# One transformer layer over a 2048-node graph, on one core: another order of work where the projections hand over to the attention loop

### Which function is being tuned?

```python
h = relu(layernorm(x))                      # x: 2048 x 256
hs, ht = layer_norm(h), layer_norm(h_target)   # with scale and bias, masked by nodemask
q = (ht @ Wq + bq).reshape(T, H, HD) / sqrt(HD)   # H = 8 heads, HD = 32
k = (hs @ Wk + bk).reshape(S, H, HD)
v = (hs @ Wv + bv).reshape(S, H, HD)
logits = where(adj != 0, einsum('thd,shd->hts', q, k), -1e30)
ctx = einsum('hts,shd->thd', softmax(logits), v).reshape(T, D)
ht = layer_norm(ht + where(mask, ctx @ Wo + bo, 0))
out = x + ht + gelu(ht @ W1) @ W2
```

### What does the change do?

Several things move. The sync engine waits, right after it has stored the first queries, until that store has landed, and loads the first head's queries of the first pair into a piece of the last keys' place (q0); before, it loaded them into qst after stacking all keys but the last quarters. The last quarter of the last group's keys is stacked after the scores that read q0. Unit 1's scores and unit 0's turns are put among the last projections on TensorE, VectorE and ScalarE. VectorE makes the first mask after shift(5) and not before it. The next pair's mask is loaded ahead of the last query store, and converted from step 6 on and not 5. The PSUM places of turns and products are exchanged in the loop, and with them the banks of the two feed-forward products.

```diff
+        q0 = kst[:, H - 1, (NG - 1) * GT:(NG - 1) * GT + PAIR]
...
-            return places[(u + (1, 0, 0, 1)[m]) % 2]
+            if n == 0:
+                return places[(0, 0, 1, 0)[m]]
+            return places[(n + (0, 1, 1, 0)[m]) % 2]
 
         def product_place(u):
-            return places[u % 2]
+            return places[(u + 1) % 2]
...
             store_queries(0)
+            for r, n in enumerate(stored_until(DC)):
+                wait(sp, s_parts[r], 16 * n)
+            for quad in range(4):
+                sp.dma_start(q0[HD * quad:HD * (quad + 1), :].bitcast(F32),
+                             parts_scr[QUADRANTS[quad], 0:HD, 0:PAIR]).then_inc(s_q0, 16)
             for k in SOURCES[:-1]:
                 stack_keys(k)
             stack_last(0)
+            stack_last(1)
 
             for g in range(0, NG, 2):
                 sp.wait_ge(s_kst[g], 16 * 3 * HG)
             sp.wait_ge(s_own, HG * (NG - 1))
-            for r, n in enumerate(stored_until(DC)):
-                wait(sp, s_parts[r], 16 * n)
-            load_queries(sp, 0, 0, slice(0, 1), s_q0)
-            stack_last(1)
             load_queries(sp, 0, 0, slice(1, H))
             stack_last(2)
+            for k in range(LAST_SOURCE + 1, len(STEPS) - 1):
+                store_queries(k)
+            sp.wait_ge(s_qk, UCH)
             stack_last(3)
-            for k in range(LAST_SOURCE + 1, len(STEPS)):
-                store_queries(k)
+            for r in range(FR):
+                sp.wait_ge(s_parts[r], 16 * stored_until(DC * NG)[r])
+            load_adj(sp, 1, s_adj1)
+            store_queries(len(STEPS) - 1)
...
             sp.wait_ge(s_own, HG * NG)
-
-            load_adj(sp, 1, s_adj1)
             load_queries(sp, 1, 1)
...
@@ GpSimd
-            stack_own(LAST_SOURCE, len(STEPS), (1, 2, 3))
+            stack_own(LAST_SOURCE, len(STEPS), (1, 2))
...
+                    if isinstance(i, int) and i == 0 and t == 1:
+                        pool.wait_ge(s_qk, UCH)
+                        pool.wait_ge(s_nm, 2)
+                        stack_own(LAST_SOURCE, len(STEPS), (3,))
...
@@ ScalarE
             high(7, 0)
+            copy_full(0, 0, 1)
+            exps(0, 1)
             high(7, 1)
-            for w in range(1, BU):
+            copy_full(0, 0, 2)
+            exps(0, ROWS)
+            for j in (5, 6, 7):
+                copy_full(0, 0, j)
+            for w in range(2, BU):
                 step(0, w, True, False)
...
@@ VectorE
+            shift(5)
             dve.wait_ge(s_adj0, 16)
             m0 = mask[:, 0, :, :].rearrange("p a n -> p (a n)")
             dve.tensor_scalar(m0, m0.bitcast(I32), 0.0, NEG, ALU.is_equal, ALU.mult).then_inc(s_m0, 1)
-            shift(5)
...
             low(6, (1,))
-            low(7)
-            for w in range(1, BU):
+            copy_full(0, 0, 0)
+            low(7, (0,))
+            masked_min(0, UCH)
+            masked_min(0, UCH + 1)
+            low(7, (1,))
+            copy_full(0, 0, 3)
+            masked_min(0, UCH + 2)
+            copy_full(0, 0, 4)
+            masked_min(0, UCH + 3)
+            for w in range(2, BU):
                 step(0, w, True, False)
...
@@ TensorE
             project(7, 0)
+            turn_probs(0, 0, 0)
+            pe.wait_ge(s_qst[0], 64)
+            keys_ready(1)
+            scores(0, UCH)
             project(7, 1)
-            pe.wait_ge(s_qst[0], 64)
+            scores(0, UCH + 1)
+            turn_probs(0, 0, 1)
+            scores(0, UCH + 2)
+            scores(0, UCH + 3)
+            turn_probs(0, 0, 2)
+            turn_probs(0, 0, 3)
             pe.wait_ge(s_psel, 1)
-            for w in range(1, BU):
+            for w in range(2, BU):
                 step(0, w, True, False)
```

More of the change, by code:

```diff
@@ L319, in wait, with turn_place, turned_bank @@
             eng.wait_ge(s, value)
-        def turn_place(u, m):
-            return places[(u + (1, 0, 0, 1)[m]) % 2]
+        def turn_place(n, m):
+            if n == 0:
+                return places[(0, 0, 1, 0)[m]]
+            return places[(n + (0, 1, 1, 0)[m]) % 2]
         def product_place(u):
-            return places[u % 2]
-        def turned_bank(u, j):
-            return turn_place(u, j // 2)[j % 2][:].rearrange("p (s t) -> p s t", t=HALF)
+            return places[(u + 1) % 2]
+        def turned_bank(n, j):
+            return turn_place(n, j // 2)[j % 2][:].rearrange("p (s t) -> p s t", t=HALF)
         def half_of_turned(u, j):
@@ L409, in load_adj, with load_queries @@
                 adj[bass.ds(pair * PAIR, PAIR), :].rearrange("(b p) n -> p b n", p=P)).then_inc(s, 16)
-        def load_queries(sp, pair, b, heads=slice(0, H), s=None):
+        def load_queries(sp, pair, b, heads=slice(0, H)):
             for quad in range(4):
@@ L416, in load_queries @@
                     parts_scr[QUADRANTS[quad], :, bass.ds(pair * PAIR, PAIR)].rearrange(
-                        "(h d) n -> d h n", d=HD)[:, heads, :]).then_inc(s_qst[b] if s is None else s, 16)
+                        "(h d) n -> d h n", d=HD)[:, heads, :]).then_inc(s_qst[b], 16)
         @block.sync
@@ L645, in _ @@
             pool.wait_ge(s_const, 1)
-            PIECES = 16
+            PIECES, CONVERT_FROM = 16, 6
             step = [0]
@@ L751, in body @@
                                        ALU.min).then_inc(s_nm, 1)
-                    if fresh and 5 <= j < 5 + PIECES // 2:
+                    if isinstance(i, int) and i == 0 and t == 1:
+                        pool.wait_ge(s_qk, UCH)
+                        pool.wait_ge(s_nm, 2)
+                        stack_own(LAST_SOURCE, len(STEPS), (3,))
+                    if fresh and CONVERT_FROM <= j < CONVERT_FROM + PIECES // 2:
                         load = 16 * (i + 2) if p == 1 else 16 * (i + 1)
-                        for k in (2 * (j - 5), 2 * (j - 5) + 1):
+                        for k in (2 * (j - CONVERT_FROM), 2 * (j - CONVERT_FROM) + 1):
                             convert(pp, k, (s_adj0, s_adj1)[pp], load)
@@ L888, in copy_full @@
                 wait(act, s_trA, (i * BU + u) * len(SCALAR_FULLS) + at + 1)
-                act.activation(half_of_turned(u, j), turned_bank(u, j), ACT.Copy).then_inc(s_evA, 1)
+                act.activation(half_of_turned(u, j), turned_bank(i * BU + u, j), ACT.Copy).then_inc(s_evA, 1)
             def copy_context(i, u):
@@ L971, in gelu @@
                     for dst in (gel[:, f, :], gelh[:, f, :]):
-                        act.activation(dst, bank[4 + f % 2], ACT.Gelu_apprx_tanh).then_inc(s_g, 1)
+                        act.activation(dst, bank[6 + f % 2], ACT.Gelu_apprx_tanh).then_inc(s_g, 1)
             mask3(0)
@@ L1106, in copy_full @@
                 wait(dve, s_trD, (i * BU + u) * len(VECTOR_FULLS) + at + 1)
-                dve.tensor_copy(half_of_turned(u, j), turned_bank(u, j)).then_inc(s_evD, 1)
+                dve.tensor_copy(half_of_turned(u, j), turned_bank(i * BU + u, j)).then_inc(s_evD, 1)
             def masked_min(i, n):
@@ L1249, in back @@
                     dve.wait_ge(s_xh, GB * g + j + 1)
-                    dve.tensor_tensor(xres[:, j, :], bank[6 + j % 2][:, 0:D], xres[:, j, :],
+                    dve.tensor_tensor(xres[:, j, :], bank[4 + j % 2][:, 0:D], xres[:, j, :],
                                       ALU.add).then_inc(s_y1, 1)
@@ L1383, in scores @@
                     at = half * CH + k * GT
+                    q = q0 if i == 0 and n < UCH else qst[:, p % 2, h, :]
                     mm = pe.matmul(score[n % 2][:, k * GT:(k + 1) * GT],
-                                   qst[:, p % 2, h, c * P:(c + 1) * P], kst[:, h, at:at + GT],
+                                   q[:, c * P:(c + 1) * P], kst[:, h, at:at + GT],
                                    start=True, stop=True)
@@ L1395, in turn_probs @@
                 if n == 0 and m == 0:
+                    pe.wait_ge(s_tc, len(STEPS) * DC)
+                elif n == 0 and m == 1:
+                    pe.wait_ge(s_evD, 1 + VECTOR_FULLS.index(0))
+                    pe.wait_ge(s_evA, 1 + SCALAR_FULLS.index(1))
+                elif n == 0 and m == 2:
                     pe.wait_ge(s_lo, len(STEPS) * DC)
-                elif n == 0 and m == 1:
-                    pe.wait_ge(s_tc, len(STEPS) * DC)
+                elif n == 0:
+                    pe.wait_ge(s_evA, 1 + SCALAR_FULLS.index(2))
+                    pe.wait_ge(s_evD, 1 + VECTOR_FULLS.index(3))
                 elif m == 0:
@@ L1411, in turn_probs @@
                     pe.wait_ge(s_evD, len(VECTOR_FULLS) * n + 1 + VECTOR_FULLS.index(3))
-                elif n >= 1:
+                else:
                     pe.wait_ge(s_ctx, n)
@@ L1546, in project_out, with turns_copied @@
                     mm.then_inc(s_wo, 1)
-            def drained():
+            def turns_copied():
                 pe.wait_ge(s_evD, NPAIR * H * len(VECTOR_FULLS))
                 pe.wait_ge(s_evA, NPAIR * H * len(SCALAR_FULLS))
```

(8 more changed lines are left out.)

### What did one profiled run look like?

The page is one execution under the profiler, slowest core; times in us unless marked ns, Lnnn a source line. Parts: engine busy times, 40 slices in busy tenths (PEclk is TensorE's granted clock), DMA queues, the critical chain, the costliest instruction groups (busy, mean ns, idle before and its releaser), DMA issues.

```text
span 651.4 us, 19122 instructions
## 1 busy us (share of the span) xinstructions
PE 615.6 (95%) x7689; PEld 420.9 (65%) x7689; DVE 550.1 (84%) x1028; ACT 530.7 (81%) x818; POOL 258.8 (40%) x388
## 2 busy tenths in 40 slices
PE   4999799999999999999999999999999999999998
PEld 3565466666666666666666666666666666889887
DVE  6998798999899989998999899989998998676832
ACT  3667699999999999999999999999999976442641
POOL 3586047016404620650362066026306552631521
PEclk9999899999999999999999999999999999999999
DMA  8988830330060024006001600510091123130120
GB/s 295 354 192 190 294 100 10 134 72 2 11 195 11 3 80 132 2 11 195 11 3 28 185 2 12 163 42 3 10 308 41 37 76 108 30 98 33 33 65 33
DMA packets 39361, 58.72 MB, mean 90 GB/s; under 512 B 3149, under 2 KB 30698, under 8 KB 37098
## 3 DMA queue, kind: packets, MB, share of 16 engines
q1 hardware_dynamic: 39274, 57.50, 29.5%
HBM read 42.74 MB, written 8.46 MB: 79 GB/s over the span
## 4 chain that ended last, share of the span: by engine, by line
PE 54%; DVE 30%; issue 3%; ACT 1%; POOL 0%; DVEq 0%
DVE prob L1127 22%; PE score L1384 14%; PE pv L1446 9%; PE trA L1446 9%; DVE probT L1107 5%; PE pv L1424 3%; PE trA L1424 3%; PE score L1543 2%; PE trB L1457 1%; PE trA L1567 1%; PE trB L1567 1%; PE trA L1569 1%; PE trB L1569 1%; PE trA L1568 1%; PE trB L1568 1%
## 5 line engine op out<-in xcount | busy, mean ns | idle before, releaser
L1127 DVE CUSTOM_DVE_ANT_0 prob<-score,mask 128x1024 f32<-128x1024 f32 x256 | 307.7, 1220 | 44.8 <-PE score L1384 42.1
L875 ACT ACTIVATE prob<-prob,minrow 128x2048 f32<-128x2048 f32 x128 | 256.5, 2004 | 0.9 <-POOL minrow L748 0.4
L1384 PE MATMUL score<-kst,qst 128*128 128x512 f32 x512 | 173.0, 439 | 11.9 <-DVE minhalf L1127 10.0
L748 POOL TENSOR_SCALAR minrow<-minhalf 128x1 f32<-128x1 f32 x128 | 37.3, 291 | 280.7 <-DVE minhalf L1127 280.7
L681 POOL TENSOR_SCALAR mask<-mask 128x256 f32<-128x256 int32 x112 | 120.9, 1080 | 8.9
L1384 PEld LDWEIGHTS score<-kst,qst 128*128 128x128 f32 x512 | 81.4, 189 | 57.7 <-DVE minhalf L1127 36.5
L1424 PEld LDWEIGHTS pv<-ident,prob 64*128 64x128 f32 x1024 | 73.2, 138 | 40.6 <-DVE probT L1107 15.7
L1424 PEld LDWEIGHTS trA<-ident,prob 64*128 64x128 f32 x1024 | 73.1, 138 | 40.2 <-DVE probT L1107 15.0
L1424 PE MATMUL pv<-ident,prob 64*128 64x64 f32 x1024 | 88.2, 227 | 4.4 <-DVE cin L1047 1.1
L1424 PE MATMUL trA<-ident,prob 64*128 64x64 f32 x1024 | 88.3, 227 | 3.9 <-DVE probT L1107 1.1
L1424 PE MATMUL trC<-ident,prob 64*128 64x64 f32 x1024 | 89.3, 228 | 0.0
(11 more groups left out here) (167 smaller groups left out, 969.2 us busy)
## 6 DMA issues: line engine op xcount, KB each, us to landing
mask<-in_adj SPq DMA_DIRECT2D x8, 2048.0 KB, 9.2
qst<-parts_scr SPq DMA_DIRECT2D x28, 256.0 KB, 10.0
kst<-qst SPq DMA_DIRECT2D x48, 128.0 KB, 2.4
parts_scr<-mask SPq DMA_DIRECT2D x6, 512.0 KB, 7.1
ctx_scr<-csum SPq DMA_DIRECT2D x16, 128.0 KB, 1.9
mask<-in_L_gnn_W SPq DMA_DIRECT2D x2, 1024.0 KB, 7.2
htin<-in_L_gnn_h_target SPq DMA_DIRECT2D x4, 512.0 KB, 4.0
mask<-in_x SPq DMA_DIRECT2D x4, 512.0 KB, 3.9
```

The costliest lines, as they stand in the source:

```text
L748: pool.tensor_scalar(minrow[:, t % (MR // 2):t % (MR // 2) + 1], minhalf[:, 2 * t % MR:2 * t % MR + 1], minhalf[:, (2 * t + 1) % MR:(2 * t ...
L875: act.activation(a, a, ACT.Exp, bias=minrow[:, t % (MR // 2):t % (MR // 2) + 1], scale=-1.0, accum_out=denrow[:, p % 2, c, h:h + 1]).then_ ...
L1127: dve.tensor_tensor_reduce(out=prob[:, PLACE[t % PR], half * CH:(half + 1) * CH], in0=score[n % 2][:], in1=mask[:, p % 2, c, half * CH:(ha ...
L1384: mm = pe.matmul(score[n % 2][:, k * GT:(k + 1) * GT], qst[:, p % 2, h, c * P:(c + 1) * P], kst[:, h, at:at + GT], start=True, stop=True)
```

### How fast was the old version?

| what | value |
|---|---|
| time, median of 3 runs | 652.05 us (651.78 to 652.2) |
| profiled execution: time, span | 653.21 us, 651.4 us |
| busy: TensorE, VectorE, ScalarE, GpSimd | 95%, 84%, 81%, 40% |
| mean time of a mask and minimum (L1127), x256 | 1220 ns |
| issue to landing of one stacking copy, median | 2.4 us |
| granted TensorE clock from 76 to 78 us | 0.50 of full speed |
| granted TensorE clock over the span | 0.997 |

### What was expected?

Past 80 us the loop was taken as bound by TensorE with the same work. Sum: 652.05 - 3.1 (handover gain) + 2.3 (later first scores) = 651.3 us, range 648.3 to 653.4.

### Faster or slower?

The edit cost 1.1% of the run time.

| | before | changed |
|---|---|---|
| time, median | 652.12 us (651.78 to 653.21, 4 runs) | 659.56 us (658.82 to 660.06, 4 runs) |
| ratio to before, 95% interval | | 1.0109 (1.0097 to 1.0121) |
| span of the profiled execution | 651.4 us | 658.3 us |
| granted TensorE clock over the span | 0.997 | 0.992 |

The change costs 7.4 us. All of it comes up before 95 us; from the thirteenth piece of mask and minimum to the end both kernels take the same 563.8 and 563.9 us.

The account below looks back on a forecast made before the run.

Parts of the forecast that it names:

- the mask's earlier load lies off the path: Next pair's mask load, issued earlier: claimed, with the exchanged banks, to lie off the path; no term in the sum.
- The clock term: TensorE's halved clock from 76 to 78 us: claimed not to come back elsewhere, included in the 3.1 us gain.
- worst case: Stacking recovers nothing, first scores 3.5 us late, half clock again in the handover for 1.6 us of lost work: 653.6 us.
- The early wait for the first query store: Sync engine ahead of stacking: store lands at 29.7 us, stacking begins at 31.5, first scores start 2.3 us later.
- the slack of the stacking: In the 39 copies' 27.01 us: little more than 3 us slack, less issue gaps; they end between 54.9 and 56.6.
- The gain of the handover's new order: Between last projections and loop, filling VectorE's 3.9 us idle: third unit comes 3.1 us sooner after the first scores.

Follow-up runs that it names:

- both moves: Changed kernel with the bias store ahead of the mask load and the first queries' wait and loads after the first source group's stacking: 648.31 us, 0.9931 of before.

### Why was the prediction wrong?

Forecast were 651.3 us, with 648.3 to 653.4 as range; the kernel took 659.56 us against 652.12.

"Piece" below is one mask and minimum of VectorE, four to a unit of the attention loop. The bias row is the output bias; it lies in the second half of probT until it is stored.

**The main cause: a 1 KB store put behind a 2 MB load.** The change loads the next pair's mask ahead of the last query store, and thereby ahead of the store of the bias row. VectorE and ScalarE wait for that store before they overwrite the row at the loop's second unit. Before, the store went out at 71.46 us, 4.3 us ahead of the mask's load; its packet moved some 2 us later, and nothing waited for it. In the changed kernel it goes out at 76.40, its packet moves at 84.8 to 85.0 us after another 2.90 MB, and it is waited for until 85.49: VectorE stands idle for 6.06 us, ScalarE for 6.17 us, and TensorE for 5.4 us. With the bias store alone put ahead of the load, the changed kernel took 654.08 us, 5.5 us less, with the mask's load still at the same time. With the mask's load alone moved ahead in the kernel before, that kernel took 657.62 us, 5.5 us more, with 4.64 us of wait for the same store. On each DMA engine descriptors are consumed in ring order, as the Trainium skill has it in "DMA: Bandwidth & Descriptors", section "Queues, rings and completion order". By that rule a small store's turn on an engine comes after what was issued ahead of it in the same ring, and the traces agree: the packet moved 7.5 to 8.8 us after its issue in the three kernels that have the mask's load ahead of it, and at most 2.2 us after it in three that don't.

**The step that failed** was the sentence that the mask's earlier load lies off the path. It put that move at nothing and gave no reason. The mask's data are indeed needed by no one until the second pair, but the load stands in the queue ahead of a store that two engines wait for, and that cost 6.1 us between the eighth and the ninth piece (7.88 us, and 1.74 with the store put ahead).

**The clock term was left out of the sum.** The forecast took it that the half clock wouldn't come back, and kept it for its worst case, at 1.6 us. It came back, behind a wait that the forecast didn't have: TensorE had nothing to do from 81 us on, was granted 0.50, that is 1.2 GHz, from 84 to 90 us, and the four pieces from the ninth to the thirteenth took 8.31 us. In the two kernels without the bias wait they took 7.19 us, so the clock cost 1.1 us. With both waits away the granted clock was 1.0 over the span. The Trainium skill says in "TensorE: Matmul & The Clock Gate", section "What's actually happening", that the throttled state is the default and activity releases it; each stretch at 0.50 looked at here followed a stretch in which TensorE was kept waiting.

**The early wait for the first query store was seen, and sized too small.** The forecast had the first scores 2.3 us later, and they came 3.3 us later (59.66 against 56.35 us). Two terms of it were off. The store was taken to land at 29.7 us, 8.1 us after the start of its first issue; but it is two issues, and the second starts at 22.3 us in the profile before, which gives 30.4 us. In the changed kernel the loads behind the wait went out at 30.36 us, and stacking began at 32.14 and not 31.5. And the slack of the stacking was nearer to 2 than to 3 us: its first 39 copies ended at 57.0 us, after 24.9 us where they had taken 27.01, and the forecast had them end between 54.9 and 56.6. With the wait and the four loads put after the first group's stacking, the changed kernel took 655.40 us, 4.2 us less. With the wait alone put into the kernel before, that kernel took 5.5 to 6.0 us more. Some 2.8 us of that were half clock behind a TensorE that had waited 4.14 us for its first queries: its first scores took 0.5 us longer, and the second piece came 5.44 us after the first and not 3.13.

**The forecast's worst case was added up too low.** It gives 653.6 us for first scores 3.5 us late and 1.6 us of half clock, but 652.05 - 3.1 + 3.5 + 1.6 is 654.05. And a stacking that recovers nothing would end at 31.5 + 27.01 = 58.5 us and land at 60.9, 4.5 us behind 56.35 and not 3.5. So the range ended below what its own terms allow; without the wait for the bias store they would still not have reached 659.56 us.

**The gain of the handover's new order was right in its mechanism, and larger than forecast.** Forecast were 3.1 us up to the loop's third unit, with the half clock of the profiled execution of before in it. With both costs taken away, the stretch from the first piece to the ninth took 19.45 us and not 23.51, so 4.1 us, of which some 1.1 us are that half clock, which most executions of before had not. The whole kernel took 648.31 us then, 0.9931 of before. The change was thus a gain that a wait and a load in the wrong place turned into a loss. Between the two profiles, -4.1 for the new handover up to the ninth piece and +0.3 behind it, +3.3 for the early wait net of what the earlier queries give, +6.1 for the bias store and +1.1 for the clock behind it are +6.7 us, against 6.9 between the spans.

### What carries over to other kernels?

When a DMA is moved, look at what is issued behind it on the same engine, down to the smallest store, and at who waits for that: a 1 KB store, waited for only because it frees a buffer (it is read back some 400 us later), took 9 us behind a 2 MB load and a 1 MB store. A wait in an engine that issues for everybody belongs where it has already been met; here the same wait cost 4 us at 21 us of the span, and nothing one group of copies later. After each long wait of TensorE, count the half clock behind it as well: it was 1.1 us on top behind 5.4 us of wait and 2.8 us behind 4.14 us.

### What did the runs show that was not expected?

The kernel before comes in two lengths. Of its 37 executions on record beside the experiments, the 22 with a granted clock of 1.0 took 651.6 to 652.2 us but for three (652.80, 657.16 and 1117.81 us, of unknown cause), and the 15 with 0.997 took 652.7 to 653.8 us. The profiled one, with 653.21 us and 0.50 from 76 to 79 us, is of the second kind; so a half clock of some 3.4 us seen in a profile, worth 1.1 us, need not be in the median execution. The kernel with both moves had 1.0 or 0.999 in all nine executions and took 647.81 to 648.85 us.

The length of a wait of TensorE doesn't settle alone what clock follows. With the early wait put into the kernel before, TensorE was idle for 4.14 us before its first scores and was granted half clock from 59 to 65 us. In the changed kernel it was idle for 1.52 us at the same place and kept 1.00. But earlier in the changed kernel three waits of 0.96, 0.16 and 0.16 us between 43 and 46 us were followed by 0.50 from 46 to 49 us. That stretch isn't seen to cost anything: the chain of waits runs through the stacking of the keys there, and TensorE waited for those keys afterwards.
